# First norm: shift and scale weights regrouped by column halves, and two query units that begin on the first half

### What is the reference?

```python
mod = (_silu(c) @ wmod).reshape(2, 6, 1, -1)            # c: 2 x 512, wmod: 512 x 3072
sa, ca, ga, sb, cb, gb = (mod[:, i] for i in range(6))  # shift, scale and gate of two layers
ga, gb = (sign(g) * maximum(abs(g), 0.25) for g in (ga, gb))
h = layernorm(x) * (1 + ca) + sa
q = h @ Wq.T + bq                                       # every fourth of 32 heads is used: 8 heads of 128
sig = elu(q) + 1
retrieved = (sig @ M) / (sig @ z + 1e-6)                # by head
x = x + ga * (repeat(retrieved, 4) @ Wo.T)
h = layernorm(x) * (1 + cb) + sb
x = x + gb * (h @ base_W.T + base_b + lora(h))          # 8 routed experts of rank 16
```

### What does the change do?

The host arranges the two weight blocks anew. The first block now holds shift and scale of columns 0 to 255, the second one shift and scale of columns 256 to 511; each is still 1 MB. So the result of the first block is enough to modulate `k` = 0 and 1, and that of the second serves `k` = 2 and 3. The first block is loaded through ScalarE's queue at the start of the kernel, beside the tiles of batch 0 on SyncE's queue, and the first query weights go ahead of the second block. On TensorE the second `mod_rows` moves behind the last of the four row transposes, and its transpose behind the first eight query matmuls. VectorE finishes the second block after the parts of `k` = 0 and 1, ScalarE evacuates it between the modulations of `k` = 1 and 2, and units 0 and 1 take their 24 matmuls in the order high (0, 1), low (0, 1), high (2, 3), low (2, 3).

```diff
+        def mod1(k, b):
+            return (mods[:, k // 2, c + k % 2, b:b + 1] for c in (0, 2))
...
             for t in range(TPB):
                 sp.dma_start(x_sb[:, t, :], x_d[t]).then_inc(x_in[t], 16)
-            load("mod0")
+            sp.dma_start(ring[:, slot("wq0"), 0:2 * KC * D], wq_d[0][:, 0:2 * KC * D]).then_inc(wq_first, 16)
             load("mod1")
-            sp.dma_start(ring[:, slot("wq0"), 0:2 * KC * D], wq_d[0][:, 0:2 * KC * D]).then_inc(wq_first, 16)
...
         @block.scalar
         def _(act):
+            act.dma_start(ring[:, slot("mod0"), :], wmod_d[0]).then_inc(ring_in[slot("mod0")], 16)
             act.wait_ge(c_in, 16)
...
             mod_evac(0)
-            mod_evac(1)
 
             act.wait_ge(t_done, TPB)
-            act.wait_ge(mods_ready, 2)
+            act.wait_ge(mods_ready, 1)
             for k in range(KC):
+                if k == 2:
+                    mod_evac(1)
+                    act.wait_ge(mods_ready, 2)
                 modulate(k, 0, 0, k, HT[:, 0, 0, k, :], ps_h[k][:, :]).then_inc(hi_ready, 1)
...
-                if i % 2 == 0:
+                if i < 2:
+                    step(dve.tensor_reduce(dst, src, AX.X, ALU.add))
+                    dve.tensor_scalar(dst[:, 2:4, :], dst[:, 2:4, :], 1.0, None, ALU.add).then_inc(mods_ready, 1)
+                elif i == 2:
                     dve.tensor_reduce(dst, src, AX.X, ALU.add).then_inc(mods_ready, 1)
...
             mod_finish(0, 0)
-            mod_finish(1, 1)
-            dve.wait_ge(mods_ready, 2)
+            dve.wait_ge(mods_ready, 1)
             for k in range(2):
                 ln1_full(k)
                 ln1_lo(k)
+            mod_finish(1, 1)
             ln1_lo(2)
             ln1_lo(3)
...
             mod_rows(0)
             ln1_transpose(0)
             ln1_transpose(1)
-            mod_rows(1)
             mod_transpose(0)
             ln1_transpose(2)
+            ln1_transpose(3)
+            mod_rows(1)
+
+            for u in range(2):
+                query(u, 0, (0, 1))
             mod_transpose(1)
-            ln1_transpose(3)
-
-            query(0, 0)
-            query(1, 0)
-            query(0, 1)
-            query(1, 1)
+            for u in range(2):
+                query(u, 1, (0, 1))
+            for half in range(2):
+                for u in range(2):
+                    query(u, half, (2, 3))
...
+    wmod = arr("L0_wmod").reshape(KC, P, 6, HID).transpose(2, 1, 0, 3)
+    halves = [np.concatenate([wmod[0, :, :, c:c + HID // 2], wmod[1, :, :, c:c + HID // 2]], 2) for c in (0, HID // 2)]
+    whole = [wmod[i] for i in range(2, 6)]
...
-        "wmod": arr("L0_wmod").reshape(KC, P, 6, HID).transpose(2, 1, 0, 3).reshape(6, P, KC * HID),
+        "wmod": np.stack(halves + whole).reshape(6, P, KC * HID),
```

More of the change, by code:

```diff
@@ L396, in modulate @@
             def modulate(n, layer, b, k, dst, src):
-                return act.activation(dst, src, ACT.Identity, bias=mods[:, 2 * layer, k, b:b + 1],
-                                      scale=mods[:, 2 * layer + 1, k, b:b + 1])
+                shift, scale = mod1(k, b) if layer == 0 else (mods[:, i, k, b:b + 1] for i in (2, 3))
+                return act.activation(dst, src, ACT.Identity, bias=shift, scale=scale)
             def ln1_chunk(n):
@@ L565, in ln1_full @@
                 dve.wait_ge(hi_ready, k + 1)
-                dve.tensor_scalar(hfull[:, k, :], ps_h[k][:, :], mods[:, 1, k, 0:1], mods[:, 0, k, 0:1],
+                shift, scale = mod1(k, 0)
+                dve.tensor_scalar(hfull[:, k, :], ps_h[k][:, :], scale, shift,
                                   ALU.mult, ALU.add).then_inc(full_dve, 1)
@@ L872, in ln2_transpose, with query @@
                 ins.then_inc(t_done, 1)
-            def query(u, half):
+            def query(u, half, ks=range(KC)):
                 b, h = divmod(u, HEADS)
-                if half == 0:
+                if half == 0 and ks[0] == 0:
                     if b == 0:
@@ L881, in query @@
                         pe.wait_ge(sig_ready, u - 1)
-                for k in range(KC):
+                for k in ks:
                     if h == 0:
@@ L887, in query @@
                                         start=(half == 0 and k == 0 and w == 0), stop=(half == 1 and k == KC - 1))
-                if half == 1:
+                if half == 1 and ks[-1] == KC - 1:
                     ins.then_inc(q_done, 1)
```

### What does the profiler show before the change?

The page is one execution under the profiler, slowest core; times in us unless marked ns, Lnnn a source line. Parts: engine busy times, 40 slices in busy tenths (PEclk is TensorE's granted clock), DMA queues, the critical chain, the costliest instruction groups (busy, mean ns, idle before and its releaser), DMA issues.

```text
span 185.4 us, 2475 instructions
## 1 busy us (share of the span) xinstructions
PE 171.0 (92%) x868; PEld 130.9 (71%) x868; DVE 119.6 (64%) x283; ACT 73.0 (39%) x146; POOL 81.5 (44%) x102
## 2 busy tenths in 40 slices
PE   6777969999999899999997999999999999999890
PEld 3244638887566666546675789898988989899780
DVE  3572987569662668736697386396865555666673
ACT  3014663439925535474102663342423306044410
POOL 7308999601110182445992269819330312223023
PEclk9969999999999999999999999999999999999999
DMA  5999999999999991000110000000101010100004
GB/s 134 350 369 417 410 424 419 288 216 207 214 286 224 240 251 43 4 0 0 11 46 0 0 4 0 0 2 0 60 0 57 0 57 4 57 0 22 37 0 170
DMA packets 6299, 23.27 MB, mean 125 GB/s; under 512 B 1296, under 2 KB 1296, under 8 KB 4368
## 3 DMA queue, kind: packets, MB, share of 16 engines
q1 hardware_dynamic: 5296, 16.83, 24.1%
q0 software_dynamic: 992, 6.30, 16.8%
HBM read 21.03 MB, written 2.10 MB: 125 GB/s over the span
## 4 chain that ended last, share of the span: by engine, by line
PE 72%; DVE 14%; DMA 4%; issue 3%; ACT 3%; SPq 1%; POOL 1%; ACTq 0%; DVEq 0%
PE bank L886 20%; PE bank L959 19%; PE bank L984 4%; PE bank L985 4%; PE bank L983 4%; DMA ring<-wmod_dram 4%; PE bank L938 4%; PE bank L829 3%; PE bank L1003 3%; PE bank L860 2%; PE bank L926 2%; DVE HT L561 2%; PE bank L871 2%; PE bank L901 2%; DVE gates L604 1%
## 5 line engine op out<-in xcount | busy, mean ns | idle before, releaser
L886 PE MATMUL bank<-HT,WQ 128*128 128x512 f32 x192 | 48.6, 400 | 2.7 <-ACT HT L398 1.2
L886 PEld LDWEIGHTS bank<-HT,WQ 128*128 128x128 f32 x192 | 35.0, 188 | 15.4 <-issue 4.8
L398 ACT ACTIVATE hfull<-bank,mods 128x128 f32<-128x128 f32 (+1 forms) x38 | 16.7, 507 | 28.7 <-PE bank L871 27.8
L959 PE MATMUL bank<-MW_hi,ql 128*128 128x512 f32 x64 | 25.0, 391 | 0.0
L611 DVE SCALAR_TENSOR_TENSOR sig<-bank,bqs,et 128x512 f32<-128x512 f32 x16 | 12.0, 748 | 17.1 <-ACT et L445 17.1
L443 ACT ACTIVATE et<-bank,bqs 128x512 f32<-128x512 f32 x16 | 11.0, 684 | 27.3 <-PE bank L886 24.6
L985 PE MATMUL bank<-WQ,HT 128*128 128x328 f32 x64 | 20.0, 312 | 0.0
L983 PE MATMUL bank<-WQ,HT 128*128 128x328 f32 x64 | 20.0, 312 | 0.0
L289 POOL TENSOR_SCALAR rs<-mv 128x1 f32<-128x1 f32 (+1 forms) x10 | 3.0, 299 | 32.4 <-DVE mv L549 32.2
L368 POOL TENSOR_TENSOR x_sb<-et,x_sb 128x512 f32<-128x512 f32 x7 | 9.0, 1292 | 18.0 <-DVE et L773 17.9
L561 DVE TENSOR_TENSOR HT<-hfull,HT 128x512 fp32r<-128x512 f32 x16 | 12.6, 801 | 5.9 <-ACT HT L432 4.6
(11 more groups left out here) (142 smaller groups left out, 343.5 us busy)
## 6 DMA issues: line engine op xcount, KB each, us to landing
ring<-wmod_dram SPq DMA_DIRECT2D x6, 1024.0 KB, 9.0
wosum<-wo_dram POOLq DMA_DIRECT2D x6, 1024.0 KB, 11.6
x_sb<-x_dram SPq DMA_DIRECT2D x8, 256.0 KB, 7.4
wosum<-wo_dram SPq DMA_DIRECT2D x2, 1024.0 KB, 11.9
out_dram<-x_sb SPq DMA_DIRECT2D x8, 256.0 KB, 2.0
ring<-fw_dram SPq DMA_DIRECT2D x2, 655.0 KB, 9.7
ring<-wq_dram SPq DMA_DIRECT2D x2, 512.0 KB, 10.9
ring<-wq_dram SPq DMA_DIRECT2D x1, 1024.0 KB, 8.4
```

The source lines that it names most:

```text
L398: return act.activation(dst, src, ACT.Identity, bias=mods[:, 2 * layer, k, b:b + 1], scale=mods[:, 2 * layer + 1, k, b:b + 1])
L886: ins = pe.matmul(ps_main[u % 2][:, :], WQ[:, w, h, k, :], HT[:, b, half, k, :], start=(half == 0 and k == 0 and w == 0), stop=(half == 1 ...
L959: ins = pe.matmul(ps_main[t % 2][:, :], lhs, MW[w][:, h, :], start=(h == 0 and a == 0 and w == 0), stop=(h == HEADS - 1 and a == 1))
```

### What were the times without the change?

| | before |
|---|---|
| median of 3 runs | 186.53 us |
| lowest and highest | 186.36 and 187.34 us |
| profiled execution, its own time | 187.41 us |
| span of the profile | 185.4 us |
| PE busy | 171.0 us (92%) |
| VectorE busy | 119.6 us (64%) |
| ScalarE busy | 73.0 us (39%) |
| GpSimd busy | 81.5 us (44%) |
| share of PE and of DVE in the chain that ended last | 72% and 14% |
| waits of PE that the trace names, longest | 2.1 us for the load of the modulation weights |

### What did the forecast say?

The VectorE chain to unit 2, where TensorE's gapless stretch starts, was the bound: modulation at 15.2 us plus 9.1 us to the last low part gives 24.3 against 24.16 us, hence 186.5 us, range 185.2 to 187.8 us.

### Faster or slower?

Run time went up by 4.1%.

The changed kernel takes 194.68 us (median of 4, 194.39 to 194.88) against 186.74 us for the kernel before on the same chip: ratio 1.041, 95% interval 1.038 to 1.044, so 4.1% slower. The profiled spans are 192.8 us and 185.4 us, 7.4 us apart.

What follows compares the result with a forecast made beforehand.

Steps and rivals of the forecast that it cites:

- where it is decided: Start of TensorE's gapless query units: unit 2 waits for the VectorE chain, and what remains reaches the end about one to one.
- the length of the new order: From first modulation to last low part: about 9.1 us, where it was 6.9 us, through reordered VectorE and ScalarE work.
- the late tiles: First block loading beside the row tiles: last tile's statistics start 1 to 2 us later, taken as 1.5 us.
- everything behind them on VectorE: VectorE work after the last tile's statistics: shifts later with them, taken as 1.5 us, so modulation starts at 15.2 us.
- the query weights' earlier arrival: Query weights landing sooner: claimed not to help, since unit 2 waits for the same VectorE chain.
- VectorE's limit: Earliest first modulation: mask operations end at 13.04 us, finishing the first block takes 0.6 us, so about 13.7 us, 3.5 us sooner.
- strongest way to the other side: Two queues fill the DMA engines sooner: tiles lose only 0.4 us, low parts end at 23.2 us, kernel 185.5 us.

### Why was the prediction wrong?

The prediction was 186.5 us (185.2 to 187.8) with nearly no effect likeliest; measured were 194.68 us, 4.1% slower.

**The main cause of the loss** is the first weight block, loaded through ScalarE's queue beside the four row tiles. With that load alone put back behind the tiles, and everything else as changed, the kernel took 186.3 us, 0.998 times the kernel before (0.994 to 1.002). In the changed kernel three costs come with it: late tiles, a collision of VectorE with GpSimd, and a halved clock on TensorE. The new order has a part in the last: with the new loads put into the kernel before, which took 190.9 us, the profile shows the clock at 1.00 there. Whether the second queue or the place beside the tiles counts was not separated.

**Right: where it is decided.** The prediction looked at the start of unit 2, reached over VectorE, and expected TensorE to pass the delay on one to one. Unit 2 started 5.6 us later (32.90 against 27.26 us). Units 2 and 3 ended 7.2 us later, so within them it was not one to one; from there on it was, as the span grew by 7.4 us.

**Right: the length of the new order.** It put the last low part 9.1 us behind the first modulation instead of 6.9 us. It was 9.23 us, and 8.96 us with the first block behind the tiles.

**Mis-sized: the late tiles.** It took 1.5 us for the later statistics, by the landing of the last tile; the last tile's started 2.1 us later (9.08 against 6.99 us), and what set them was the first tile, behind which VectorE did all four without a gap. The Trainium skill, "DMA: Bandwidth & Descriptors", section "Issuing engines are not separate DMA queues", says that transfers started by different engines run on the same 16 DMA engines and interleave. The trace agrees: the first tile landed 5.5 us after its issue instead of 2.6 us, statistics of the first tile could start at 6.66 us instead of 3.81 us, and `c`, a load of 4 KB, released ScalarE at 4.45 us instead of 2.35 us.

**The step that failed: "everything behind them on VectorE" was shifted with its old durations.** The sum moved the norm and mask operations by the lateness of the tiles and kept their length, and it said of the query weights' earlier arrival only that it does not help. It hurt: the weights landed at about 10.2 us, the norm operations had slipped to 11.41 us, and GpSimd began to split the weights at 11.46 us, behind the same operation of its own that releases the norm. The two ran together. The four norm operations took 4.44 us instead of 1.83 us, the last mask operation 1.26 us instead of 0.16 us, and later the bias scaling 1.76 us instead of 0.71 us. So the first modulation came at 19.53 us, not 15.2 us. Of these 4.3 us, 2.6 us are the norm operations, 1.1 us the mask operation and 0.6 us the tiles. Held back until the norm operations were done, GpSimd let them take 1.83 us again, and the kernel took 190.5 us (189.1 to 192.3). The Trainium skill, "SBUF — State Buffer", section "SBUF: two separate sides", describes it: GpSimd and a VectorE operation that is in a 2-port mode, or has two inputs in SBUF, take one shared pair of ports as an exclusive lock held for a whole instruction; the first to start gets it and the other blocks. The trace agrees where it can be read: the mask operation, of 128x1 elements and with two inputs, began 0.01 us behind an operation of GpSimd and ended together with it after 1.26 us. Who came first is less clear for the norm operations, as the first of them is recorded 0.05 us ahead of GpSimd's and took 0.95 us instead of 0.54 us all the same.

**Missing: the clock.** The prediction counted no cost behind unit 2's start. TensorE had been idle for 2.12 us ahead of it, the granted clock fell to 0.50 between 34 and 36 us, which is the 1.2 GHz level, and the 24 matmuls of units 2 and 3 took 7.33 us instead of 5.72. With two extra matmuls put into the gap they took 5.72 us, and the kernel 192.2 us, of which an earlier start of unit 2 in that run is a part.

**What the new order is worth.** With the first block behind the tiles the first modulation started at 13.77 us, near the 13.7 us that the prediction named as VectorE's limit. That was partly luck: the mask operations began 0.30 us earlier than before, and the last of them met GpSimd and took 0.49 us instead of 0.16 us. Unit 2 started at 25.74 us, 1.5 us earlier than before, with a span of 184.0 us against 185.4. The timed runs show no gain: 186.30 against 186.60 us, with an interval that includes no difference. Most of the profiled 1.4 us is the choice of executions, as the profile before is of one of 187.4 us and that of the other kernel of one of 186.1 us; over all executions timed side by side the median spans are 184.5 and 184.3 us. So the new order with its loads in a good order is worth about nothing, which is what the prediction expected of the whole change. The prediction's "strongest way to the other side", 185.5 us, needed tiles late by only 0.4 us; it did not come to pass because the tiles were late by 2.1 us. The new order with the loads exactly as before took 190.1 us; in the profile of its longest execution the early matmuls waited 3.2 us for the split query weights and held up the second block's transpose. So the prediction's claim that early weights do not help was wrong both ways: in that profile the new order needs them, and behind late tiles they collide.

**What adds up.** To the start of unit 2: first modulation 2.28 us later (17.25 to 19.53), 2.32 us more to the last low part (6.91 to 9.23), and 1.04 us more from there to unit 2 (3.10 to 4.14), mostly the stretched bias scaling; that is 5.64 us. The slower clock adds 1.61 us (7.33 less 5.72). Of this, the loads and the new order have a share each. With the new loads alone in the kernel before, the first modulation started at 19.54 us as well, since VectorE reached it no sooner; so in the changed kernel the early start that the new order is for was gone, and its longer way to the last low part remained. That is 2.47 us at the start of unit 2 (30.43 to 32.90), which with the clock's 1.61 us is the 4.1 us between the two spans (188.7 and 192.8 us).

### What carries over to other kernels?

Before a load is put on a second queue to start sooner, look at the small loads whose landing starts the longest chain: a transfer of 1 MB beside four tiles of 256 KB made the first tile 2.9 us late. When a chain of VectorE operations moves in time, don't move it with its old durations; lay GpSimd's timeline over its new place, since four operations of 1.83 us became 4.44 us there. And when a start slips behind an idle gap on TensorE, count the slow matmuls that may follow: here they cost 1.6 us.

### What did the runs show of the hardware?

Holding GpSimd back made the kernel faster by about 4.1 us (194.7 to 190.5 us), and two useless matmuls made it faster by 2.5 us (194.7 to 192.2 us; 2.0 us by the ratios), 1.6 us of it by the clock. The margin between the harmless and the costly case was small: with the first block behind the tiles, the norm operations ended at 10.93 us and the weight split began at 11.09 us; in the changed kernel they began at 11.41 us, and the split at 11.46 us. Between 11 and 16 us each of the four norm operations ended 0.28 to 0.29 us behind the end of one of GpSimd's, and none of GpSimd's was stretched by more than 0.2 us. A gap of 1.66 us ahead of unit 2, in the kernel with the new loads alone, left the clock at 1.00, while gaps of 2.12 us, in the changed kernel and in the one where GpSimd waits, were followed by 0.50 and 0.52. The length of one gap does not tell it alone: a gap of 2.64 us ahead of the first query matmuls of the changed kernel, and one of 2.19 us (7.44 to 9.63 us) with the first block behind the tiles, left the clock at 1.00.
